# A graph network on one core: where the edge counts are turned, what holds an edge group's pattern, and how the heads spread their row maxima

**Profile.** The page is one execution under the profiler, slowest core; times in us unless marked ns, Lnnn a source line. Parts: engine busy times, 40 slices in busy tenths (PEclk is TensorE's granted clock), DMA queues, the critical chain, the costliest instruction groups (busy, mean ns, idle before and its releaser), DMA issues. The chain is left out here.

```text
span 9618.6 us, 169271 instructions
## 1 busy us (share of the span) xinstructions
PE 6772.9 (70%) x35186; PEld 4683.6 (49%) x35186; DVE 7745.8 (81%) x22320; ACT 4776.8 (50%) x9313; POOL 6341.4 (66%) x5363
## 2 busy tenths in 40 slices
PE   3776648888768888768888862264465446999996
PEld 2554435555445555445555542222122212999996
DVE  8776659999869999869999963498889888666675
ACT  0221137777747777748888852132233223444443
POOL 1777766666546666636666637288889867666664
PEclk9999999999979999969999986586788678555565
DMA  3111136666766666766666686755456454332234
GB/s 107 26 27 25 31 85 164 163 163 164 141 110 164 163 163 163 148 102 178 174 174 175 175 125 235 263 189 193 173 195 213 169 196 151 65 59 59 60 61 39
DMA packets 1671368, 1305.79 MB, mean 136 GB/s; under 512 B 1400850, under 2 KB 1470690, under 8 KB 1646578
## 3 DMA queue, kind: packets, MB, share of 16 engines
q1 hardware_dynamic: 1458518, 1025.63, 35.0%
q0 software_dynamic: 171168, 267.28, 16.8%
q10 hardware_dynamic: 41468, 10.42, 0.5%
HBM read 767.45 MB, written 535.24 MB: 135 GB/s over the span
## 5 line engine op out<-in xcount | busy, mean ns | idle before, releaser
L1093 POOL DMA_INDIRECT got<-table_conv,rec x2880 | 2771.7, 962 | 1471.2 <-issue 1191.4
L1404 POOL DMA_INDIRECT edges_by_src<-held_meta,held_place x782 | 1799.9, 2302 | 583.4 <-DMA held_place<-held_slots 347.2
L1114 PE MATMUL ps_count<-hot_src,hot 128*128 128x500 f16 (+1 forms) x6720 | 1631.2, 374 | 423.7 <-DVE snap L1235 415.1
L1198 ACT ACTIVATE hot_src<-distance,ones 128x1500 f16<-128x1500 f32 (+1 forms) x720 | 1173.0, 1629 | 24.6
L715 POOL DMA_INDIRECT got<-table_heads,rec x880 | 872.2, 991 | 469.3 <-issue 232.5
L329 POOL DMA_INDIRECT edges_by_dst<-send,slots x782 | 856.5, 1095 | 425.4 <-issue 237.8
L1114 PEld LDWEIGHTS ps_count<-hot_src,hot 128*128 128x128 f16 x6720 | 641.8, 110 | 981.2 <-issue 653.0
L1570 PE MATMUL ps_dense<-dense_tiles,table_nodes 128*65 128x512 f32 (+1 forms) x2100 | 849.7, 558 | 252.2 <-DVE dense_tiles L1662 252.2
L1217 DVE TENSOR_SCALAR hot_src<-column,rec 128x1000 f16<-128x1000 f16 (+3 forms) x2160 | 1007.8, 472 | 0.0
L1235 DVE TENSOR_TENSOR snap<-snap,ps_count 128x1000 f32<-128x1000 f32 (+1 forms) x720 | 903.7, 1255 | 112.4 <-DMA edge_totals<-snap 112.2
L1191 ACT ACTIVATE distance<-column,rec 128x1000 f32<-128x1000 f16 (+1 forms) x720 | 848.1, 1178 | 0.0
(11 more groups left out here) (272 smaller groups left out, 15864.9 us busy)
## 6 DMA issues: line engine op xcount, KB each, us to landing
edge_totals<-snap SPq DMA_DIRECT2D x480, 500.0 KB
dense_tiles<-edge_counts SPq DMA_DIRECT2D x150, 1600.0 KB
edge_totals<-snap SPq DMA_DIRECT2D x240, 600.0 KB
dense_tiles<-edges_absent SPq DMA_DIRECT2D x150, 800.0 KB
attr<-edges_by_dst SPq DMA_DIRECT2D x720, 64.0 KB
got<-table_conv,rec POOLq DMA_INDIRECT x2880
edge_counts<-dense_tiles SPq DMA_DIRECT2D x25, 1600.0 KB
dense_tiles<-edge_totals SPq DMA_DIRECT2D x12, 3200.0 KB
```

What stands on the lines that cost most here:

```text
L1093: pool.indirect_dma_start(got[:, slot, t, :], None, table, bass.IndirectOffsetOnAxis(ap=rec[:, slot, t, 0:1].bitcast(I32), axis=0),).then_ ...
L1114: m = pe.matmul(ps_count[:, n, 0:size], hot16[:, sl, :], hot_src[:, sl % 2, t, at:at + size], start=t == 0, stop=t == G - 1)
L1198: act.activation(hot_src[:, sl % 2, G - 2:G, :].rearrange("p t s -> p (t s)")[:, width - half:2 * width], distance[:, :], ACT.Relu, scale= ...
L1404: pool.indirect_dma_start(self.table, bass.IndirectOffsetOnAxis(ap=self.place[0:part, c:c + 1], axis=0), self.meta[0:part, c, :], None).th ...
```

**Starting point.**

| what | value |
| --- | --- |
| median of three runs | 9618.49 us (9606.54 to 9622.59) |
| profiled execution, its own time | 9620.48 us |
| span of its trace | 9618.6 us |
| busy TensorE, VectorE, ScalarE, GpSimd | 70%, 81%, 50%, 66% |
| first gather of the edge loops to the last one | 1334.8 to 5735.5 us |
| first scatter of the dense part to the last one | 5797.7 to 8116.7 us |
| first gather of the heads to the last one | 8203.4 to 9513.1 us |

**Reference program.**

```python
def _transformer_conv(x, src, dst, eattr, ...):
    ...
    alpha = jnp.sum(q[dst] * kj, axis=-1) / jnp.sqrt(jnp.float32(C))
    m = jax.ops.segment_max(alpha, dst, num_segments=n)
    a = jnp.exp(alpha - m[dst])
    ...
    out = jax.ops.segment_sum(a[..., None] * vj, dst, num_segments=n)
    ...
def _gat_layer(x, src, dst, W, a_src, a_dst, b, n):
    h = x @ W
    al = h @ a_src
    ar = h @ a_dst
    logit = jax.nn.leaky_relu(al[src] + ar[dst], SLOPE)
    alpha = _segment_softmax(logit, dst, n)
    out = jax.ops.segment_sum(alpha[:, None] * h[src], dst, num_segments=n)
    return out + b
    ...
def _L3_gnn_ref(x, edge_index, Wq, bq, Wk, bk, Wv, bv, Wo, bo):
    ...
    scores = (q_i * k_j).sum(axis=-1) / scale
    edge_max = scores.max(axis=1)
    node_max = jax.ops.segment_max(edge_max, row, num_segments=N)
    exp = jnp.exp(scores - node_max[row][:, None])
    ...
```

**Change tried.** It has three parts. In `attend_rows` VectorE makes the pattern in fp16 alone; TensorE turns it by a product with an fp16 identity, and ScalarE copies it to float32. `turn_counts` is no longer a phase: its work stands in the first `gat_layer`, between the projection and the rest, with one buffer in place of two for the differences; the minimum over masks takes each mask where it was made; `SHARES` has six entries, the first of ten batches. In the heads, ScalarE scales an identity by each row's maximum and one product of a matrix of ones with the four diagonals spreads the maxima over all partitions; VectorE subtracts what keeps other nodes away and reduces in one instruction.

```diff
-        neg = sb("neg", [P, 2, G, P])
-        cand = sb("cand", [P, M, G, P])
+        away = sb("away", [P, RING, G * P])
+        offers = sb("offers", [P, 2, G * P])
+        diag = sb("diag", [P, G, P])
...
-                        pe.wait_ge(s["cand_ready"], g + 1)
+                        pe.wait_ge(s["diag_ready"], g + 1)
                         if past(g, 1):
                             pe.wait_ge(s["group_max_ready"], g)
-                        for h in range(M):
-                            for t in range(G):
-                                m = pe.transpose(ps_cand[:, h, t, :], cand[:, h, t, :], st.ident[:, :])
-                        m.then_inc(s["cand_turned"], 1)
+                        pe.matmul(ps_cand[:, :], st.ones[:, :], diag[:, :, :].rearrange("p g e -> p (g e)"), start=True,
+                                  stop=True).then_inc(s["cand_turned"], 1)
                     if on(0):
                         pe.wait_ge(s["hot_ready"], i + 1)
                         if past(i, 1):
-                            pe.wait_ge(s["hot_t_ready"], i)
+                            pe.wait_ge(s["away_ready"], i)
...
-                        act.wait_ge(s["hot_ready"], i + 1)
-                        if past(i, 2):
-                            act.wait_ge(s["cand_ready"], i - 1)
-                        act.activation(neg[:, slot % 2, :, :], hot[:, slot, :, :], ACT.Identity, scale=BIG,
-                                       bias=st.minus_big[:, 0:1]).then_inc(s["neg_ready"], 1)
                         act.wait_ge(s["hot_turned"], i + 1)
                         if past(i, RING):
                             act.wait_ge(s["maxed"], i - (RING - 1))
                         act.activation(hot_t[:, slot, :, :], ps_hot[:, :, :], ACT.Identity).then_inc(s["hot_t_ready"], 1)
+                        act.activation(away[:, slot, :], ps_hot[:, :, :].rearrange("p g e -> p (g e)"), ACT.Identity,
+                                       scale=-BIG, bias=st.big[:, 0:1]).then_inc(s["away_ready"], 1)
...
                         act.wait_ge(s["logits_ready"], g + 1)
-                        act.wait_ge(s["neg_ready"], g + 1)
                         if past(g, 1):
                             act.wait_ge(s["cand_turned"], g)
-                        for h in range(M):
-                            for t in range(G):
-                                bias = top[:, par, t:t + 1] if heads else logit[:, par, t, h:h + 1]
-                                m = act.activation(cand[:, h, t, :], neg[:, par, t, :], ACT.Identity, bias=bias)
-                        m.then_inc(s["cand_ready"], 1)
+                        for t in range(G):
+                            m = act.activation(diag[:, t, :], st.ident[:, :], ACT.Identity, scale=top[:, par, t:t + 1])
+                        m.then_inc(s["diag_ready"], 1)
...
-                        dve.tensor_reduce(group_max[:, :], ps_cand[:, :, :, :].rearrange("p m g e -> p m (g e)"), AX.X,
-                                          ALU.max).then_inc(s["group_max_ready"], 1)
                         par, was = slot % 2, (slot + 1) % 2
+                        wait_apart(dve, s["away_ready"], g + 1, s["carrier"])
+                        dve.tensor_tensor_reduce(offers[:, par, :], ps_cand[:, :], away[:, (slot - 2) % RING, :], 1.0, -2 * BIG,
+                                                 ALU.subtract, ALU.max, group_max[:, par, 0:1]).then_inc(s["group_max_ready"], 1)
...
-                        pe.wait_ge(s["hot_ready"], i + 1)
+                        pe.wait_ge(s["hot16_ready"], i + 1)
                         if past(i, 1):
                             pe.wait_ge(s["away_ready"], i)
-                        pe.transpose(ps_turn[:, 0:P], hot[:, slot, :], st.ident[:, :])
+                        pe.matmul(ps_turn[:, 0:P], hot16[:, slot, :], ident16[:, :], start=True, stop=True)
...
                         act.activation(away[:, slot, :], ps_turn[:, 0:P], ACT.Identity, scale=-BIG,
                                        bias=st.big[:, 0:1]).then_inc(s["away_ready"], 1)
+                        if past(i, RING):
+                            act.wait_ge(s["summed"], i - (RING - 1))
+                        act.activation(hot[:, slot, :], hot16[:, slot, :], ACT.Identity).then_inc(s["hot_ready"], 1)
...
                         dve.wait_ge(rec_in[slot], landed(i, slot, 32))
                         if past(i, RING):
-                            dve.wait_ge(s["summed"], i - (RING - 1))
+                            dve.wait_ge(s["hot_ready"], i - (RING - 1))
                             dve.wait_ge(s["counted"], i - (RING - 1))
-                        dve.tensor_scalar(hot[:, slot, :], st.iota[:, 0:P], rec[:, slot, 0, 1:2], None,
-                                          ALU.is_equal).then_inc(s["hot_ready"], 1)
                         dve.tensor_scalar(hot16[:, slot, :], iota16[:, :], rec[:, slot, 0, 1:2], None,
                                           ALU.is_equal).then_inc(s["hot16_ready"], 1)
...
-SHARES = [range(0, 6), range(6, 11), range(11, 16), range(16, 21), range(21, 26), range(26, 30), range(30, 34)]
+SHARES = [range(0, 10), range(10, 15), range(15, 20), range(20, 25), range(25, 30), range(30, 34)]
...
-def turn_counts(nc, st, dn, totals, edge_counts, absent, held, batches):
+def gat_layer(nc, st, dn, edge_counts, absent, weights, k_rows, loops, to_columns, held, batches, totals=None):
...
-    step = [tile.rearrange("p (b s) -> p b s", s=P) for tile in (dn.xt, dn.v)]
+    stride = dn.u.rearrange("p (b s) -> p b s", s=P)
...
+    gone = [tile.rearrange("p b c -> p (b c)").bitcast(mybir.dt.bfloat16) for tile in (st.q, st.skip)]
...
+            if totals is not None:
+                by_source = totals.rearrange("b p s -> p b s")
+                for b in range(NB + 1):
+                    if b < NB and b % 2 == 0:
                         n, wide = b // 2, min(2 * P, NS - b * P)
                         if n >= 2:
                             sp.wait_ge(stepped, 2 * (b - 2))
                         sp.dma_start(slab[n % 2][:, :, 0:wide], by_source[:, :, b * P:b * P + wide]).then_inc(slab_in[n % 2], 16)
                     if b >= 1:
+                        g = b - 1
+                        sp.wait_ge(owned, g + 1)
+                        sp.dma_start(edge_counts[g], whole_count[g % 2]).then_inc(kept[g % 2], 16)
+                        sp.dma_start(absent[g], gone[g % 2]).then_inc(gone_kept[g % 2], 16)
...
+            if totals is not None:
+                for b in range(NB):
+                    pe.wait_ge(stepped, 2 * (b + 1))
+                    for c, n in CHUNKS:
+                        if b >= 1:
+                            pe.wait_ge(copied, len(CHUNKS) * (b - 1) + c + 1)
+                        for k in range(n // P):
+                            m = pe.transpose(dn.ps[:, c, k * P:(k + 1) * P], stride[:, 4 * c + k, :], st.ident[:, :])
+                        m.then_inc(turned, 1)
+                pe.wait_ge(copied, len(CHUNKS) * NB)
...
+                for b in range(NB + 1):
+                    if b < NB:
+                        n, mine = b // 2, slice((b % 2) * P, (b % 2 + 1) * P)
+                        dve.wait_ge(slab_in[n % 2], 16 * (n // 2 + 1))
+                        if b >= 1:
+                            dve.wait_ge(turned, len(CHUNKS) * b)
+                        else:
+                            dve.wait_ge(projected, len(PROJ))
+                        dve.tensor_copy(stride[:, 0, :], slab[n % 2][:, 0, mine]).then_inc(stepped, 1)
+                        dve.tensor_tensor(stride[:, 1:NB, :], slab[n % 2][:, 1:NB, mine], slab[n % 2][:, 0:NB - 1, mine],
+                                          ALU.subtract).then_inc(stepped, 1)
+                    if b >= 1:
+                        g = b - 1
+                        dve.wait_ge(copied, len(CHUNKS) * (g + 1))
+                        if g >= 2:
+                            dve.wait_ge(gone_kept[g % 2], 16 * (g // 2))
+                        dve.tensor_scalar(gone[g % 2], whole_count[g % 2], 0.0, BIG, ALU.is_equal, ALU.mult).then_inc(marked, 1)
+                        dve.wait_ge(marked, g + 1)
+                        own = whole_count[g % 2][:, g * P:(g + 1) * P]
+                        dve.tensor_tensor(own, own, st.ident[:, :], ALU.add).then_inc(owned, 1)
+                        if g == 0:
+                            dve.tensor_scalar(low[:, :], gone[0], dn.al[:, 0:1], None, ALU.subtract).then_inc(lowered, 1)
+                        else:
+                            dve.wait_ge(lowered, g)
+                            dve.scalar_tensor_tensor(low[:, :], gone[g % 2], dn.al[:, g:g + 1], low[:, :],
+                                                     ALU.subtract, ALU.min).then_inc(lowered, 1)
+            for b in range(NB if totals is None else 0):
...
-            turn_counts(nc, st, dn, totals, edge_counts, absent, held, SHARES[0])
...
```

(102 more changed lines are left out.)

**Effect.** Faster: a run takes 3.0% less time than it did.

The kernel after the change takes 9322.04 us in the median (9317.51 to 9331.5), the kernel before 9612.51 us beside it (9596.37 to 9622.59): a ratio of 0.9701, 95% interval 0.9684 to 0.9717. The forecast gained 70 us on the 9618 us it started from; 290 us were gained.

What follows compares the result with a forecast made beforehand. It took VectorE to bound the edge loops and TensorE, at a granted clock of 0.60, the heads, with slab loads delayed in the dense part's turning. 9618 - 130 - 50 + 110 = 9548 us, between 9420 and 9685.

Steps and rivals of the forecast that it cites:

- The heads: forecast 110 us lost: Heads stage, 220 groups: one float32 product replacing four transposes loses 95 to 187 us, taken as 110 us lost.
- 0.85 us more per group: Heads, slow level: product of about 1.75 us replaces transposes of about 0.87 us; a 6.05 us group loses 0.85 us.
- At the fast level it said 0.43 us: Heads, fast clock level: each group loses 0.43 us by the product replacing the four transposes.
- "a little" more allowed: Heads: longer streams may hold TensorE's granted clock, 0.60, up a little; 110 us lost is taken.
- The 981 ns: Heads: each of the 512-column float32 product's two instructions takes 981 ns in the slow level, about 1.75 us together.
- a gain of over 100 us at the fast level: Heads: a clock at the fast level would turn the loss into a gain of over 100 us; no separate chance given.
- The edge loops: forecast 130 us: Three edge loops, VectorE bound: dropping the float32 pattern gains up to 173 us, 130 us after gathers and stores take some back.
- the 0.24 us: Edge loops: a group starts the float32 pattern 0.24 us before the fp16 one; dropping it saves up to 720 x 0.24 = 173 us.
- a quarter of it be lost: Edge loops: the gathers and 500 KB stores, which stay, take back about a quarter, leaving 130 us gained.
- The dense part: forecast 50 us: Dense part: first layer's mask passes and a phase boundary go, up to 45 us is given back; net gain 50 us.
- 97 us off: Dense part: 25 first-layer mask passes of 3.55 us, 89 us, and a phase boundary of about 8 us go.
- 45 allowed: Turning in the dense part: one 3.55 us pass ahead of the next slab's load in 13 pairs, 45 us at most.

**Why the prediction was wrong: the heads' clock.**

**The heads: forecast 110 us lost, measured 153 us gained.** This is the step that failed, and it is 263 us wide, more than the whole miss of 226. The forecast priced the product rightly at the slow level: it said 0.85 us more per group, and groups wholly in that level went from 6.72 to 7.54 us. At the fast level it said 0.43 us, where 0.16 was measured, from 4.31 to 4.47 us. What failed is the clock: it was taken over from the kernel before, near 0.60, with "a little" more allowed. The 110 us stand near the product's price at the fast level, 95 us, but the rest of the group's work was given nothing of that level. (The 981 ns that it took for half of the product is a mean over both levels, and a group stood at 5.98 us and not 6.05; neither moves the sum much.) In fact the clock rose to 0.83, and 104 groups lay wholly in the fast level where 27 had.

The main cause of the measured outcome is this: the array work that the product adds lifts TensorE's granted clock, and the clock returns more than the product costs. Three kernels show it. With four transposes in the product's place the clock was 0.58, and the heads took 1336.7 us in place of 1156.2. With the old kernel left whole and an unused product, or eight unused transposes, added to each group, the clock was 0.92 and 0.93 and the kernel 164 and 169 us shorter. Two more narrow it down. With the product cut in four the clock stayed at 0.84, so the length of its stream isn't the cause. With the heads part alone on the old kernel it was 0.84 and 170 us were gained, so the other two parts aren't needed. The forecast named a gain of over 100 us at the fast level, but gave it no chance of its own, and its range, down to 9420 us, left no room for it.

What limits the heads now is, as the traces have it, GpSimd. Its gathers, four to a group, start 1.25 us apart in the median. These are its waits for the next group's records from 8500 to 9000 us, in the kernel before and in the kernel after (us in total, times, longest):

```profile
POOL got L715 <- DMA rec<-edges_by_src: 81.2, 55, 2.7
...
POOL got L716 <- DMA rec<-edges_by_src: 15.9, 36, 3.0
```

In the kernel with the unused product no wait in this stretch was longer than 0.3 us. The 500 us held 334 gathers before, 386 after and 389 with the unused product, which is 5.99, 5.18 and 5.14 us for four. A group wholly at the fast level (4.47 us) is shorter than that, so at this level TensorE doesn't set the pace. Over all 220 groups the clock of 0.92 with the unused product went with 5.26 us a group, where the change has 5.28 at 0.83. No run made the gathers cheaper, so that they are the floor is read, not tested.

TensorE had hardly an idle moment before the change, 491 of 500 us busy by the records, and yet it was granted 0.60. The Trainium skill, "TensorE: Matmul & The Clock Gate", Part 1, calls the slow clock the default, which activity releases; these runs agree that added activity releases it, but a full busy column in the profile was no sign of it. The same page's Part 4 says that the fast clock does not engage for transposes. Here eight transposes, added to a loop that also holds products, took the clock from 0.60 to 0.93, just as an added product did (0.92); the measurement decides. What in the added work is counted was not settled.

**The edge loops: forecast 130 us, measured 83 us** in the two traces; as a part alone it gained 70 us, or 56 by the ratio to the kernel before. That VectorE bounds them and that ScalarE has room for the copy (309 ns a group) was right. The term was mis-sized: the forecast took the 0.24 us from one pattern's start to the other's, 173 us in all, and let a quarter of it be lost. But the fp16 pattern held VectorE for 0.16 us behind its twin and holds it for 0.21 us alone, so the time from the first pattern to the next instruction fell only from 0.366 to 0.213 us, 0.153 us a group or 110 us in all. Part of the rest went into longer waits of VectorE for the merged sums. These are its waits in the edge loops of the kernel before:

```profile
DVE sums L1306 <- issue: 64.5, 39, 4.7
DVE sums L1306 <- DMA sums_conv<-sums: 42.7, 49, 2.1
DVE sums L1306 <- PE ps_sum L1159: 19.5, 30, 2.2
```

and in those of the kernel after:

```profile
DVE sums L1302 <- DMA sums_conv<-sums: 59.0, 77, 2.8
DVE sums L1302 <- issue: 45.5, 28, 4.2
DVE sums L1302 <- PE ps_sum L1154: 33.3, 58, 2.2
```

Together 127 us became 138. The other 16 us stay open, as the loops also vary by themselves: in four traces each, the new ones took 4326, 4355, 4352 and 4342 us and the old ones 4408, 4431, 4432 and 4422 us, 80 us apart in the mean.

**The dense part: forecast 50 us, measured 54 us**, and nearly by its own terms. The forecast took 97 us off for the first layer's mask passes and a phase boundary. From the last subtraction of the turning to the first exponential's table load 138.2 us became 26.2, since the 25 mask passes, the boundary and the projection are gone from there; 10 us of these 112 only moved, as the projection now stands ahead of the turning. The turning itself went from 355.6 to 389.6 us, 34 us against 45 allowed. The fifth layer, with five batches of scatters for four, took 344.9 us in place of 331.8, which is most of the 13.9 us lost behind the first layer's start. No run has the dense part alone, so its 54 us are read from the two traces.

**What to carry to other kernels.**

Where TensorE is the limit at a low granted clock, a price at that clock is only half the answer: ask what the change does to the clock, work the sum at both levels (here a group went from 6.72 to 7.54 us at the slow level, and from 4.31 to 4.47 at the fast one), and give the lift a real chance when work is added, or a real danger when work is taken away. A cheap probe is to add unused array work and see whether the kernel becomes faster. And when one of two adjacent instructions is dropped, compare the start before the pair with the start behind it, not the distance between the two.

**What the runs showed of the hardware.**

- Unused work made a kernel faster: 220 groups took 1151 us with one unused 512-column float32 product more each, and 1310 us without.
- A busy share of 98% on TensorE went with a granted clock of 0.60, and one of 95% with 0.92.
- Float32 products and transposes of about equal array time (two instructions 0.43 us apart, eight 0.11 us apart, at the fast level) lifted the clock alike, from 0.60 to 0.92 and 0.93; with a 512-column product whole it was 0.83, and cut in four 0.84.
